# Four of ten layer 1 steps as three short-form products, with a new order of events and a new placing of the fields

**Profiler page.** How to read it: one execution, slowest core, us unless ns; L and a number is a source line. 1 busy time by engine, 2 the same in 40 slices (tenths; PEclk the granted TensorE clock), 3 DMA queues, 4 the chain that set the end, 5 groups by cost and what they waited for, 6 DMA issues and landing times.

```text
span 852.6 us, 8821 instructions
## 1 busy us (share of the span) xinstructions
PE 789.4 (93%) x2546; PEld 443.2 (52%) x2546; DVE 627.0 (74%) x512; ACT 356.5 (42%) x539; POOL 512.4 (60%) x400
## 2 busy tenths in 40 slices
PE   1038999999999999999999999999999999999997
PEld 1025555555555555555555555555655556555554
DVE  3026788877587788887887787877887878876674
ACT  0025444444544434444544444554544445444421
POOL 6767705776677756877567767777567773333210
PEclk9999999999999999999999999999999999999999
DMA  6009999999899998999999999999989988999992
GB/s 195 7 10 225 231 241 244 246 232 216 203 224 233 225 216 200 228 228 226 219 215 228 228 223 208 230 231 218 241 201 230 242 202 208 235 229 209 228 217 49
DMA packets 65805, 177.38 MB, mean 208 GB/s; under 512 B 17422, under 2 KB 22798, under 8 KB 65655
## 3 DMA queue, kind: packets, MB, share of 16 engines
q1 hardware_dynamic: 55799, 174.55, 89.1%
q0 software_dynamic: 9984, 2.58, 2.9%
HBM read 174.43 MB, written 2.63 MB: 208 GB/s over the span
## 4 chain that ended last, share of the span: by engine, by line
PE 82%; POOL 10%; issue 5%; DMA 1%; ACT 1%; DVE 1%; POOLq 0%; DVEq 0%; ACTq 0%
PE psum L756 55%; PE psum L766 9%; POOL rows L424 7%; PE psum L738 6%; PE psum L773 5%; POOL zl L429 2%; PE psum L713 2%; PE psum L731 2%; PE psum L789 2%; PE psum L721 1%; DMA rows<-tbl_dram,ids_now 1%; PE psum L781 1%; PE psum L685 0%; ACT zh L611 0%; ACT squares L610 0%
## 5 line engine op out<-in xcount | busy, mean ns | idle before, releaser
L756 PE MATMUL psum<-products,w 128*128 128x512 f32 x1216 | 552.6, 593 | 2.1 <-DVE products L496 2.1
L496 DVE TENSOR_TENSOR products<-products,psum 128x1024 f32<-128x1024 f32 x320 | 379.6, 1218 | 62.9 <-DMA products<-x_dram 56.9
L424 POOL DMA_INDIRECT rows<-tbl_dram,ids_now x312 | 311.2, 997 | 121.1 <-issue 93.6
L756 PEld LDWEIGHTS psum<-products,w 128*128 128x128 f32 x1216 | 230.6, 190 | 229.5 <-issue 201.2
L429 POOL TENSOR_TENSOR zl<-squares,zh 128x1024 fp32r<-128x1024 f32 x84 | 201.0, 2394 | 178.6 <-ACT zh L611 173.8
L610 ACT ACTIVATE squares<-psum 128x1024 f32<-128x1024 f32 (+1 forms) x128 | 117.3, 917 | 86.9 <-PE psum L738 86.5
L611 ACT ACTIVATE zh<-psum 128x1024 fp32r<-128x1024 f32 (+1 forms) x128 | 117.1, 915 | 0.0
L738 PE MATMUL psum<-xsel,sel 104*128 104x512 f32 (+1 forms) x224 | 111.5, 568 | 1.9 <-DVE xsel L486 1.9
L513 DVE TENSOR_TENSOR zh<-products,zh 64x512 fp32r<-64x512 f32 x32 | 67.2, 2098 | 60.3 <-ACT zh L617 60.0
L635 ACT ACTIVATE maps<-psum 128x512 f32<-128x512 f32 x32 | 19.1, 597 | 179.7 <-PE psum L756 169.4
L766 PE MATMUL psum<-zh,w0h 128*128 128x512 f32 x192 | 81.8, 426 | 0.2 <-ACT zh L611 0.2
(11 more groups left out here) (48 smaller groups left out, 338.0 us busy)
## 6 DMA issues: line engine op xcount, KB each, us to landing
products<-x_dram SPq DMA_DIRECT2D x640, 256.0 KB, 7.4
rows<-tbl_dram,ids_now POOLq DMA_INDIRECT x312
x_dram<-xrows SPq DMA_DIRECT2D x32, 80.0 KB
w<-w_dram SPq DMA_DIRECT2D x1, 1280.0 KB, 9.3
top<-top_dram SPq DMA_DIRECT2D x2, 512.0 KB, 10.5
squares<-w0a_dram SPq DMA_DIRECT2D x1, 448.0 KB, 3.2
products<-w0b_dram SPq DMA_DIRECT2D x1, 448.0 KB, 4.1
maps<-sel_dram SPq DMA_DIRECT2D x1, 364.0 KB
```

Source lines behind the costliest of these rows:

```text
L424: pool.indirect_dma_start(rows[:, f * DIM:(f + 1) * DIM], None, tables[f], bass.IndirectOffsetOnAxis(ap=ids_now[:, f:f + 1], axis=0)).then ...
L496: dve.tensor_tensor(to, to, hid[:, tile % 2:tile % 2 + 1, :].to_broadcast([P, PAIR, COLS]), ALU.mult).then_inc(multiplied, 1)
L756: ins = pe.matmul(acc[tile % 2], w1[:, c + n, :], products[:, prod(e), n * COLS:(n + 1) * COLS], start=(opens(e) and n == 0), stop=(closes ...
```

**Starting point.**

| what | value |
| --- | --- |
| time, median of 3 | 854.36 us (853.32 to 854.65) |
| the profiled execution, its time / its span | 854.4 us / 852.6 us |
| TensorE (PE) busy, whole span | 789.4 us, 93% |
| PE busy in 0 to 60 us / 400 to 600 us | 6.33 us / 200.00 us |
| VectorE (DVE) busy, whole span / 400 to 600 us | 627.0 us, 74% / 159.19 us |
| layer 1 multiply on DVE, 128x1024 | x320, 1218 ns each |
| ScalarE (ACT) busy / GpSimd (POOL) busy | 356.5 us, 42% / 512.4 us, 60% |
| DMA busy share in 60 to 400 / 400 to 600 us | 0.99 / 1.01 |
| DMA moved | 177.38 MB |
| granted TensorE clock | 0.998 of full speed |

**Reference program.**

```python
e = jnp.stack([tbl_f[ids[:, f]] for f in range(39)], axis=1)      # (1024, 39, 16)
z0 = jnp.einsum('bid,bjd->bdij', e, e).reshape(B, D, F0 * F0)
cur0 = relu(jnp.einsum('bdk,kl->bld', z0, W0))                    # 128 maps
next_h, direct0 = jnp.split(cur0, 2, axis=1)                      # 64 and 64
z1 = jnp.einsum('bid,bjd->bdij', e, next_h).reshape(B, D, F0 * 64)
cur1 = relu(jnp.einsum('bdk,kl->bld', z1, W1))
z = jnp.sum(jnp.concatenate([direct0, cur1], axis=1), axis=-1)
h = jnp.concatenate([z, dense_ctx], axis=1)
h = relu(h @ W_top1 + b_top1); h = relu(h @ W_top2 + b_top2); y = h @ W_top3
```

**Patch.** In every tile, four of the nine whole fp32 steps of layer 1 (F) become split steps (V): ScalarE rounds the products to fp32r, VectorE subtracts, and TensorE does three fp32r matmuls a chunk of 128 rows instead of one fp32 matmul. A V step's buffer is free when VectorE has subtracted. The weights of the V steps are split once in the setup. The order of events is new, R opens layer 0's sum and a 0 closes it, there are ten `products` buffers instead of eight, six `zh`, four `zl`, the sums over dimensions stand at fixed places, and low halves come before the multiply in VectorE's order. The first field of a pair lies on partitions 32 to 95 and the second on the outer 64, so one step is spread by three transfers instead of two.

```diff
+QUARTER = P // 4
+SPREADS = ((QUARTER, NEXT, 0), (0, QUARTER, 1), (P - QUARTER, QUARTER, 1))
-TILE_EVENTS = "FF0F0H0RFFTFFFF"
-FIRST_EVENTS = "FFZFZHZRFFTFFFF"
+TILE_EVENTS = "FVR0F0F0FVTVHVF"
+FIRST_EVENTS = "FVRZFZFZFVTVHVF"
-NSPLIT = 5
+NSPLIT = 6
+NLOW = 4
-NPROD = 8
+NPROD = 10
+ROUND_LEAD = 3
-LOW_LAG = 2
-STORE_LAG = 0
+LAG0 = 3
+LAG1 = 1
+STORE_LAG = 3
+DIRECT_PARTS, DIRECT_LAST = [(2, 4), (2, 6)], (3, 1)
+CUR_PARTS, CUR_LAST = [(3, 3), (3, 5)], (0, 2)
...
             if events[e][0] == "F":
                 engine.wait_ge(native_done, through("native", e, i))
+            elif events[e][0] == "V":
+                wait_low(engine, e, i)
...
-                for h in range(2):
+                for at, n, h in SPREADS:
...
-                    sp.dma_start(products[h * NEXT:h * NEXT + NEXT, prod(e), :].rearrange("p (n c) -> p n c", n=PAIR),
-                                 src.partition_broadcast(NEXT)).then_inc(spread[prod(e)], 16)
+                    sp.dma_start(products[at:at + n, prod(e), :].rearrange("p (n c) -> p n c", n=PAIR),
+                                 src.partition_broadcast(n)).then_inc(spread[prod(e)], 16)
...
             def low1(e, i):
+                was = user_before(e, "whole", NLOW)
+                if was is not None:
+                    wait_split(dve, was, i)
+                dve.wait_ge(rounded, through("rounds", e, i))
+                dve.tensor_tensor(zl[:, lo(e), :], products[:, prod(e), :], zh[:, half(e), :].bitcast(F32),
+                                  ALU.subtract).then_inc(low_v, 1)
...
+            def round_high(e, i):
+                act.wait_ge(multiplied, through("steps1", e, i))
+                wait_halves(act, e, i)
+                act.copy(zh[:, half(e), :], products[:, prod(e), :]).then_inc(rounded, 1)
...
+            def high1(e, i):
+                _, tile, c = events[e]
+                pe.wait_ge(rounded, through("rounds", e, i))
+                for n in range(PAIR):
+                    for w in (w1h, w1l):
+                        pe.matmul(acc[tile % 2], w[:, split_chunks.index(c), n, :],
+                                  zh[:, half(e), n * COLS:(n + 1) * COLS], start=False, stop=False)
+
+            def low1(e, i):
+                _, tile, c = events[e]
+                wait_low(pe, e, i)
+                for n in range(PAIR):
+                    ins = pe.matmul(acc[tile % 2], w1h[:, split_chunks.index(c), n, :],
+                                    zl[:, lo(e), n * COLS:(n + 1) * COLS], start=False, stop=False)
+                ins.then_inc(split1_done, 1)
```

More of the change, by code:

```diff
@@ L45 @@
 HALF = CH1 - 1
+QUARTER = P // 4
+SPREADS = ((QUARTER, NEXT, 0), (0, QUARTER, 1), (P - QUARTER, QUARTER, 1))
 LOW_AT = 64
 KR = LOW_AT + FPAD
-TILE_EVENTS = "FF0F0H0RFFTFFFF"
-FIRST_EVENTS = "FFZFZHZRFFTFFFF"
+TILE_EVENTS = "FVR0F0F0FVTVHVF"
+FIRST_EVENTS = "FVRZFZFZFVTVHVF"
 FIRST_TILES = 3
 TOWER_AT = {1: (12, "M"), 2: (8, "N")}
-AHEAD = {"F": 0, "H": 0, "0": 1, "Z": 1, "R": 1, "T": 2}
-LAYER0, LAYER1, SPLITS, TOWER = "0ZR", "FH", "0ZRH", "MNY"
-HEAD_EVENTS = [("T", 0)] + [("Z", 0)] * 2 + [("T", 1), ("Z", 0), ("R", 0)] + [("-", None)] * 3
+AHEAD = {"F": 0, "H": 0, "V": 0, "0": 1, "Z": 1, "R": 1, "T": 2}
+LAYER0, LAYER1, WHOLE, TOWER = "0ZR", "FHV", "0ZV", "MNY"
+HEAD_EVENTS = [("T", 0), ("R", 0), ("Z", 0), ("Z", 0), ("T", 1), ("Z", 0)] + [("-", None)] * 4
 TAIL_EVENTS = [("-", None)] * 6 + [(k, BLOCKS - 1) for k in TOWER]
@@ L73 @@
 ACT_LEAD = 2
+ROUND_LEAD = 3
 LOW_LEAD = 1
-LOW_LAG = 2
+LAG0 = 3
+LAG1 = 1
 SPREAD_LEAD = 6
-STORE_LAG = 0
+STORE_LAG = 3
 RELU_LAG = 3
 SUM_LAG = RELU_LAG + 3
+DIRECT_PARTS, DIRECT_LAST = [(2, 4), (2, 6)], (3, 1)
+CUR_PARTS, CUR_LAST = [(3, 3), (3, 5)], (0, 2)
 LAY_OUT_AT = 33
-GATHER_AT = 36
+GATHER_AT = 37
 GATHER_END = 30
@@ L195, in build @@
     counted = {"fills": "T" + LAYER0 + TOWER, "slots": "T" + LAYER0 + TOWER, "copies": "T", "steps0": LAYER0,
-               "splits": SPLITS, "steps1": LAYER1, "native": "FH", "rounds": "H", "low_v": "ZRH", "low_p": "0"}
+               "splits": LAYER0 + "HV", "whole": WHOLE, "splits0": LAYER0, "splits1": "HV", "steps1": LAYER1,
+               "native": "FH", "rounds": "HV", "low_v": "ZRHV", "low_p": "0"}
     upto = {}
@@ L204, in build @@
     assert not (a_block["slots"] % SLOTS or a_block["splits"] % NSPLIT or a_block["steps0"] % NSQ
-                or a_block["steps1"] % NPROD)
+                or a_block["steps1"] % NPROD or a_block["whole"] % NLOW)
+    split_chunks = sorted({c for kind, _, c in events if kind == "V"})
     def through(name, e, i):
@@ L214, in build @@
         last[layer, tile] = e
-        if kind == "H":
+        if kind in "HV":
             split_of[tile] = e
@@ L228, in half, with lo @@
         return (upto["splits"][e] - 1) % NSPLIT
+    def lo(e):
+        return (upto["whole"][e] - 1) % NLOW
     def sq(e):
@@ L257, in build @@
         zh = sb("zh", [P, NSPLIT, WIDE], F32R)
-        zl = sb("zl", [P, NSPLIT, WIDE], F32R)
+        zl = sb("zl", [P, NLOW, WIDE], F32R)
         w0h = sb("w0h", [P, CH0, MAPS], F32R)
@@ L262, in build @@
         w1x = sb("w1x", [P, 2, MAPS], F32R)
+        w1h = sb("w1h", [P, len(split_chunks), PAIR, MAPS], F32R)
+        w1l = sb("w1l", [P, len(split_chunks), PAIR, MAPS], F32R)
         sel = sb("sel", [KR, CH0, P], F32R)
@@ L311, in build @@
         low_p = sem("low_p")
-        split_done = sem("split_done")
+        split0_done = sem("split0_done")
+        split1_done = sem("split1_done")
         native_done = sem("native_done")
@@ L344, in wait_low, with wait_split @@
                 engine.wait_ge(low_v, through("low_v", e, i))
+        def wait_split(engine, e, i):
+            if events[e][0] in LAYER0:
+                engine.wait_ge(split0_done, through("splits0", e, i))
+            else:
+                engine.wait_ge(split1_done, through("splits1", e, i))
         def wait_read(engine, e, i):
@@ L349, in wait_read, with wait_halves, tile_slot @@
                 engine.wait_ge(native_done, through("native", e, i))
-            else:
-                engine.wait_ge(split_done, through("splits", e, i))
+            elif events[e][0] == "V":
+                wait_low(engine, e, i)
+            else:
+                wait_split(engine, e, i)
+        def wait_halves(engine, e, i):
+            was = user_before(e, "splits", NSPLIT)
+            if was is not None:
+                wait_split(engine, was, i)
         def kind_of(e):
             return events[e][0] if 0 <= e < n_ev else None
+        def tile_slot(e):
+            if e < head:
+                return -1, -1, -1
+            b, at = min((e - head) // per_block, BLOCKS), e - head
+            at -= b * per_block
+            for q, kinds in enumerate(block_events()):
+                if at < len(kinds):
+                    return b, q, at
+                at -= len(kinds)
+            return b, QUARTERS, at
         def dims_of(which, tile):
@@ L373, in spread_x @@
                     sp.wait_ge(x_stored[0], 16)
-                for h in range(2):
-                    if h and closes(e) and tile + 1 < TILES:
+                for at, n, h in SPREADS:
+                    if at == P - QUARTER and closes(e) and tile + 1 < TILES:
                         sp.wait_ge(x_stored[(tile + 1) % RING], 16 * ((tile + 1) // RING + 1) + i * 16)
                     src = x_dram[tile % RING, h, c:c + PAIR, :]
-                    sp.dma_start(products[h * NEXT:h * NEXT + NEXT, prod(e), :].rearrange("p (n c) -> p n c", n=PAIR),
-                                 src.partition_broadcast(NEXT)).then_inc(spread[prod(e)], 16)
+                    sp.dma_start(products[at:at + n, prod(e), :].rearrange("p (n c) -> p n c", n=PAIR),
+                                 src.partition_broadcast(n)).then_inc(spread[prod(e)], 16)
             def store_x(e, i):
@@ L427, in low0 @@
             def low0(e, i):
+                was = user_before(e, "whole", NLOW)
+                if was is not None:
+                    wait_split(pool, was, i)
                 pool.wait_ge(squared, through("steps0", e, i))
-                pool.tensor_tensor(zl[:, half(e), :], squares[:, sq(e), :], zh[:, half(e), :].bitcast(F32),
+                pool.tensor_tensor(zl[:, lo(e), :], squares[:, sq(e), :], zh[:, half(e), :].bitcast(F32),
                                    ALU.subtract).then_inc(low_p, 1)
@@ L493, in multiply @@
                 uses = sum(k in LAYER1 and prod(x) == prod(e) for x, (k, _, _) in enumerate(events[:e + 1]))
-                dve.wait_ge(spread[prod(e)], 32 * uses + i * (32 * a_block["steps1"] // NPROD))
+                dve.wait_ge(spread[prod(e)], 48 * uses + i * (48 * a_block["steps1"] // NPROD))
                 to = products[:, prod(e), :].rearrange("p (a b) -> p a b", a=PAIR)
@@ L499, in low0 @@
             def low0(e, i):
+                was = user_before(e, "whole", NLOW)
+                if was is not None:
+                    wait_split(dve, was, i)
```

(83 more changed lines are left out.)

**Predicted.** TensorE bounded the kernel before; saving it 43.5 us would give 811 us. Transfers were expected to bound the changed kernel, their faster rate saving 27 us: 854 - 27 = 827 us, range 806 to 852.

**Effect.** The edit cost 6.9% of the run time.

The changed kernel takes 914.28 us (median of four runs, 913.47 to 915.40), the kernel before 854.50 us beside it: ratio 1.0693, 95% interval 1.0679 to 1.0707. It is 60 us slower; 827 us were forecast.

The account below looks back on a forecast made before the run.

Parts of the forecast that it names:

- close to full, but not the bound: VectorE per tile: four added subtractions, 4.8 us on about 19.6; expected 22 to 23 us, without bounding the kernel.
- the new order moves it away: VectorE's small H subtraction, 2.25 us for 64x512, probably slowed by GpSimd's subtraction beside it; the new order ends that slowing.
- the new bound: DMA transfers, no longer TensorE, set the end: at 231 GB/s the 792 us of tiles become 765, 27 less.
- the strongest way to the other side: DMA engines already at their limit: each step's third transfer costs 3% more, 792 us become 816, kernel 878; slower 0.17.

**Why the prediction was wrong.**

**What held.** Three short matmuls in place of one fp32 matmul do save TensorE time: a short one took 0.23 us in the changed kernel (509.74 to 509.97 us), so three save 0.17 us of the 0.86 us that an fp32 one takes, 1.36 us a tile and 43.5 us in all. The nearest that a run came to it: with VectorE's low halves of the V steps (the four steps of layer 1 that became split) cut to 32 of 1024 columns and all matmuls kept, a tile without tower work took 22.16 us in the last block, where the kernel before took 23.26 us; in the middle of the run it took 23.05 us. The size of VectorE's work came out as forecast, but in part by luck: 22 to 23 us a tile were forecast and 733.8 us / 32 = 22.9 were measured, of which (1579 - 1223) ns x 128 / 32 = 1.4 us are a slowing by GpSimd that the forecast had taken to go away.

**The step that failed** is the conclusion from that size: VectorE "close to full, but not the bound". It read a mean over the tile as if the work could be spread over it. It can't. In the second half of a tile VectorE has a low half and a multiply to do for nearly each event, and TensorE needs the low half one event after the high one. In the first half VectorE has slack, but can't work ahead: the first low half of the second half waits for ScalarE's rounding, which stands in ScalarE's order behind squares that TensorE feeds. So TensorE, ScalarE and VectorE wait for one another in a ring, each in its own order, and TensorE's gaps are: 4.6 us before, 60 us after, 51 of them for low halves of layer 1. With ScalarE's rounding one event earlier the kernel took 895.6 us instead of 914.3; with VectorE's multiply put ahead of the low halves it was not faster (921.5 us).

**A second step failed with it**: "the new order moves it away", said of the slowing of VectorE's subtraction in the H step beside GpSimd's. That GpSimd's subtraction was the cause was right. The order moved the slowing off H (2254 to 695 ns) and off R, the step of layer 0 with 12 rows split (1820 to 683 ns), but onto the first V of the tile's second half, whose subtraction took up to 4.07 us instead of 1.22. There it lies on the path, as the low halves behind it in VectorE's order come late to TensorE. With GpSimd's subtraction cut to 32 columns the changed kernel took 874.6 us, 40 less; the same cut in the kernel before left 854.5 us against 855.8.

**The main cause**, then, of the 60 us is VectorE's low half of the V steps, late on TensorE's path: with that subtraction cut to 32 of 1024 columns the kernel took 848.1 us, 66 less. Three things together make it late: ScalarE's rounding ahead of it (19 us less with the rounding one event earlier), GpSimd's hold on it, and the work that VectorE has behind it. With the hold gone and all of VectorE's columns kept, 40 us went (874.6 us). With the columns cut and the hold kept, 66 us went: the cut subtraction still took up to 3.04 us beside GpSimd's, but VectorE caught up before TensorE needed the next low half of V (1.6 us of gaps for it instead of 44.1). The effects are not independent and don't add up. With the V steps whole again and all else of the change kept, the kernel took 864.2 us: about 10 us come from the rest of the change. They don't come from the third transfer in the middle of the run, where a tile without tower work took 23.27 us with it and 23.26 us before; which part of the new order they do come from stays open. TensorE's granted clock fell for short stretches behind some of the waits (0.66 in 410 to 415 us), but the tile with that stretch was only about 0.2 us longer than its like.

**The transfers** were taken for the new bound, since their queue was 98.3% busy at 223 GB/s. This was wrong: in the changed kernel the share was 73.8%, with three transfers a step instead of two, and slices at 287 GB/s. That kernel is slower, but with the V steps whole again, three transfers a step and the tiles at the old pace (23.27 us), the mean busy share was 0.86 at 220 GB/s, where it had been 1.01 at 223. So a full busy share was no limit. It was probably that of transfers queued behind one another while buffers came free at TensorE's pace; no run shows this by itself. So the strongest way to the other side that was named, transfers at their limit and 878 us, was wrong as well, though the time did end on that side.

On the slowing, the Trainium skill, page "SBUF — State Buffer", section "Who interferes with whom", says that a VectorE instruction with two SBUF inputs contends with a GpSimd instruction that reads SBUF. The trace agrees: all 22 slowed subtractions of the changed kernel end 1.08 to 1.10 us after GpSimd's (510.17 after 509.08 us, for one), and the multiply, with one input in PSUM, keeps its 1214 ns. The Trainium skill, page "SBUF — State Buffer", section "Summary: rules for kernel authors", says that of two such instructions the second to issue is fully blocked until the first finishes. By the starts of the records the trace does not show that order: VectorE's record began up to 0.60 us ahead of GpSimd's, and it was still VectorE's that was held. In two cases it began 0.73 us ahead, and there GpSimd's was the longer one, 2.73 and 2.72 us instead of 2.38, while VectorE's kept its 1.23 us:

```profile
718.49 1.23 DVE L566 TENSOR_TENSOR zl<-products,zh 128x1024 fp32r<-128x1024 f32 x1 [2.13 <-ACT zh L682]
...
719.22 2.73 POOL L477 TENSOR_TENSOR zl<-squares,zh 128x1024 fp32r<-128x1024 f32 x1
```

**What to carry to other kernels.**

When work moves from a full engine to one that has room on average, ask in which part of the period the room lies and when the consumer needs the result: an in-order engine can't use slack that comes before its input does. Before an order is changed, list the instructions that another engine slows, and see on which of them the new order puts that slowing; where nobody waits it is free, where TensorE waits it can cost its full length (2.8 us of slowing in a subtraction; tiles of 26.1 to 26.4 us, which took 23.3 to 23.7 with GpSimd's subtraction cut short). A DMA share near 100% with many transfers queued is no proof of a limit; look for the best rate in short slices, and for who waits for the data.

**What the runs showed of the hardware.**

- A VectorE subtraction of 128x1024 with both inputs in SBUF took 1.21 to 1.25 us with GpSimd's subtraction cut short, and up to 4.07 us beside the full one, which itself kept its 2.4 us. GpSimd's gathers beside it did not slow it.
- The hold does not depend on the length of the held instruction: cut to 128x32, the same subtraction took 0.19 us alone and up to 3.04 us beside GpSimd's, ending 0.05 to 0.06 us after it.
- The same DMA engines that showed a busy share of 98.3% at 223 GB/s moved 279 to 287 GB/s in 5 us slices of the changed kernel, with more and smaller transfers.
- TensorE's granted clock fell after some stretches with gaps (2.98 of 5 us busy from 405 to 410 us, then a mean of 0.66 for the next 5 us, between its levels of 1.2 and 2.4 GHz) and was back at 1.00 in the 5 us after that; after another (2.98 of 5 us busy from 510 to 515 us) it stayed at 1.00.
